# Multiplying queries and keys on VectorE straight from the projection's bank

**Profiler page.** One profiled execution on the slowest core, in us unless ns is written; L12 is line 12 of the kernel. 1 busy time (PEld: TensorE's weight loads), 2 busy tenths in 40 slices (PEclk: granted clock), 3 DMA queues, 4 the chain that ended last, 5 costly groups with the idle time before them and its releaser, 6 DMA issues.

```text
span 222.4 us, 3528 instructions; the slowest of 8 cores (217.3 to 222.4 us)
## 1 busy us (share of the span) xinstructions
PE 188.3 (85%) x1339; PEld 133.9 (60%) x1339; DVE 100.8 (45%) x263; ACT 65.8 (30%) x156; POOL 55.9 (25%) x86
## 2 busy tenths in 40 slices
PE   0588899999999999698899999965878399699992
PEld 0477788868888887476763436321852086466881
DVE  4394724657769988855153511220170031000743
ACT  2368361137242244874101250200133000000132
POOL 0165445066516475770100000000010000000123
PEclk9999969999999999999999999996599969999999
DMA  5949999960392099999967999999999999990002
GB/s 112 287 126 267 305 332 337 352 251 4 109 355 102 7 317 286 319 330 362 343 265 212 295 309 329 351 342 354 345 327 324 352 352 334 362 354 29 0 0 96
DMA packets 11449, 56.92 MB, mean 256 GB/s; under 512 B 1686, under 2 KB 3480, under 8 KB 5416
## 3 DMA queue, kind: packets, MB, share of 16 engines
q1 hardware_dynamic: 11432, 56.70, 76.8%
HBM read 56.17 MB, written 0.52 MB: 255 GB/s over the span
## 4 chain that ended last, share of the span: by engine, by line
PE 32%; DMA 30%; DVE 10%; issue 9%; POOL 8%; SPq 7%; ACT 2%; POOLq 0%; DVEq 0%; ACTq 0%
DMA slots<-in_experts 27%; PE bank L1310 4%; PE bank L1377 4%; SPq L340 4%; PE bank L1412 3%; PE bank L1229 3%; DMA wo<-in_wo 3%; POOL q L458 3%; PE bank L1186 2%; POOL small L424 2%; DVE q L827 2%; PE bank L1195 2%; SPq L343 1%; PE bank L1144 1%; PE bank L1478 1%
## 5 line engine op out<-in xcount | busy, mean ns | idle before, releaser
L1144 PE MATMUL bank<-wx 128*128 128x512 f32 (+1 forms) x114 | 26.2, 378 | 0.4 <-DVE wx L776 0.4
L1144 PEld LDWEIGHTS bank<-wx 128*128 128x128 f32 x114 | 19.3, 196 | 4.2 <-DVE wx L776 0.9
L1310 PE MATMUL bank<-cst 128*128 128x128 f32 x143 | 19.5, 278 | 0.5 <-DVE small L1039 0.5
L424 POOL TENSOR_TENSOR small<-small 128x2 f32<-128x2 f32 (+1 forms) x19 | 12.7, 668 | 26.8 <-DVE small L764 14.8
L1310 PEld LDWEIGHTS bank<-cst 128*128 128x128 f32 x143 | 16.0, 144 | 4.4 <-issue 4.2
L1377 PE MATMUL bank<-slots,hcur 128*32 128x512 f32 x144 | 16.3, 594 | 0.1
L1229 PE MATMUL bank<-wo,q 128*128 128x256 f32 x64 | 16.0, 382 | 0.2 <-DVE q L827 0.2
L1412 PE MATMUL bank<-slots,at 128*32 128x256 f32 x160 | 11.8, 410 | 5.1 <-DMA slots<-in_experts 5.1
L1013 DVE COPY g_sb<-bank 128x512 f32<-128x512 f32 x4 | 2.8, 692 | 28.2 <-PE bank L1377 28.2
L1039 DVE TENSOR_TENSOR small<-small,bank 128x8 f32<-128x8 f32 x4 | 0.7, 163 | 31.7 <-PE bank L1420 31.7
L447 POOL TENSOR_TENSOR kq<-q,kq 128x512 f32<-128x512 f32 x8 | 10.2, 1276 | 14.6 <-ACT kq L550 11.6
(11 more groups left out here) (247 smaller groups left out, 360.1 us busy)
## 6 DMA issues: line engine op xcount, KB each, us to landing
slots<-in_experts SPq DMA_DIRECT2D x27, 1024.0 KB, 20.8
over_wx<-in_experts SPq DMA_DIRECT2D x10, 1024.0 KB, 23.2
over_kq<-in_experts SPq DMA_DIRECT2D x2, 1024.0 KB, 26.2
over_val<-in_experts SPq DMA_DIRECT2D x2, 1024.0 KB, 27.6
over_st<-in_experts SPq DMA_DIRECT2D x2, 1024.0 KB, 26.8
over_th<-in_experts SPq DMA_DIRECT2D x2, 1024.0 KB, 28.2
over_q<-in_experts SPq DMA_DIRECT2D x2, 1024.0 KB, 25.3
slots<-in_wqkv SPq DMA_DIRECT2D x3, 512.0 KB, 8.2
```

What stands on the lines that cost most here:

```text
L424: return nc.gpsimd.tensor_tensor(to, of, minus_half[:, 0:to.shape[1]], ALU.pow)
L1144: ins = nc.tensor.matmul(dst, wt[:, k, cols], r[:, k], start=n == 0, stop=n == 3 * KC - 1)
L1310: nc.tensor.transpose(bank[to][:, 0:P], ident, ident)
```

**Old kernel.**

| what | value |
|---|---|
| median of 3 runs | 224.14 us (223.52 to 227.95) |
| span of the profiled execution, slowest core | 222.4 us |
| TensorE busy | 188.3 us (85%) |
| VectorE busy | 100.8 us (45%) |
| ScalarE busy | 65.8 us (30%) |
| GpSimd busy | 55.9 us (25%) |
| eight products on GpSimd, L447 | 10.2 us, 1276 ns each |
| chain that ended last | TensorE 32%, DMA 30%, VectorE 10%, issue 9%, GpSimd 8% |
| largest single link of that chain | experts' weights, DMA, 27% |

**Task.**

```python
# x: (4, 1024, 256); 8 heads of 64
h = layernorm(x)
q, k, v = h @ Wq + bq, h @ Wk + bk, h @ Wv + bv
# per position: one score per head, softmax over the heads
attn  = softmax(einsum('bhd,bhd->bh', q_t, k_t) * scale)
state = decay * state + (1 - decay) * attn[..., None] * v_t   # scan over positions
out   = q * states + sigmoid(q * aug_param)
out   = layernorm_affine(out @ Wo + bo)
x = x + layernorm(out)
# then 16 slots read all positions (attention), each passes through
# an expert of its own (256 -> 1024 -> 256, gated), and the positions read the slots
x = x + layernorm(slot_ffn(layernorm(x)))
```

**Change tried.** The key projection is no longer copied out. VectorE reads it in its bank, adds the key bias and multiplies by the query in one operation. The products get four buffers instead of two, and a semaphore of their own frees the key's bank. ScalarE loses eight operations, GpSimd eight, and VectorE gains eight at fixed places of its order.

```diff
-        ks, qk = (kq_words.rearrange("p (w a t) -> p w a t", w=2, a=2)[:, i] for i in range(2))
+        qk = kq_words.rearrange("p (c t) -> p c t", c=CH)
...
-            return (proj_out, 2 * CH * b + i + 1) if i < 2 * CH else (val_made, BJ * b + i - 2 * CH + 1)
+            if i < 2 * CH:
+                return (q_made, CH * b + i // 2 + 1) if i % 2 == 0 else (qk_made, CH * b + i // 2 + 1)
+            return val_made, BJ * b + i - 2 * CH + 1
...
-            def q_times_k(b, c):
-                n = CH * b + c
-                pool.wait_ge(proj_out, 2 * n + 2)
-
-                wait(pool, sum_done, n - 1)
-                nc.gpsimd.tensor_tensor(qk[:, c % 2], q[:, b, c], ks[:, c % 2], ALU.mult).then_inc(qk_made, 1)
...
-            rate1(0); rate1(1); wk_low(0); wk_low(1); rate1(2); q_times_k(0, 0); q_times_k(0, 1); rate1(3); wv_low()
-            q_times_k(0, 2); q_times_k(0, 3); wo_centre(); q_times_k(1, 0); q_state(0, 0); q_state(0, 1)
-            q_state(0, 2); q_times_k(1, 1); q_times_k(1, 2); q_state(0, 3); q_times_k(1, 3); rate2(0, 2); rate3(0, 2)
+            rate1(0); rate1(1); wk_low(0); wk_low(1); rate1(2); rate1(3); wv_low()
+            wo_centre(); q_state(0, 0); q_state(0, 1)
+            q_state(0, 2); q_state(0, 3); rate2(0, 2); rate3(0, 2)
...
-            def k_out(b, c):
-                p = PER * b + 2 * c + 1
-                act.wait_ge(proj_done, p + 1)
-
-                wait(act, qk_made, CH * b + c - 1)
-                nc.scalar.activation(ks[:, c % 2], bank[p % PROJ_BANKS], ACT.Identity, bias=bk_c[:, c:c + 1]).then_inc(proj_out, 1)
...
+            def q_times_k(b, c):
+                p = PER * b + 2 * c + 1
+                dve.wait_ge(proj_done, p + 1)
+                dve.wait_ge(q_made, CH * b + c + 1)
+
+                wait(dve, sum_done, CH * (b - 1) + c + 1)
+                nc.vector.scalar_tensor_tensor(out=qk[:, c], in0=bank[p % PROJ_BANKS], scalar=bk_c[:, c:c + 1], in1=q[:, b, c],
+                                               op0=ALU.add, op1=ALU.mult).then_inc(qk_made, 1)
...
-            ln1(0); wq_low(0); xn_out(0); ln1(1); x_low(0); xn_out(1); wq_low(1); rates(); x_low(1); ln1(2)
-            wo_means(); centre_rows(); ln1(3); fold_queries_out(); xn_out(2); xn_out(3); rows_low(0); x_low(2)
+            ln1(0); wq_low(0); xn_out(0); ln1(1); x_low(0); xn_out(1); wq_low(1); rates(); x_low(1)
+            q_times_k(0, 0); ln1(2); q_times_k(0, 1); wo_means(); centre_rows(); ln1(3)
+            q_times_k(0, 2); fold_queries_out(); xn_out(2); xn_out(3); q_times_k(0, 3); rows_low(0); x_low(2)
             x_low(3); softmax_centre(0); softmax_divide(0); weigh(0, 0); weigh(0, 1); weigh(0, 2); m_biases()
-            weigh(0, 3); scan(0, 0); scan(0, 1); inner(0, 0); scan(0, 2); sum_rows(); inner(0, 1); inner(0, 2)
-            rows_low(1); scan(0, 3); inner(0, 3); ln2_gain(0); ln2_gain(1); ln2_shift(0); softmax_centre(1)
+            weigh(0, 3); scan(0, 0); q_times_k(1, 0); scan(0, 1); q_times_k(1, 1); inner(0, 0); scan(0, 2); sum_rows()
+            inner(0, 1); q_times_k(1, 2); inner(0, 2); rows_low(1); scan(0, 3); q_times_k(1, 3); inner(0, 3); ln2_gain(0); ln2_gain(1); ln2_shift(0); softmax_centre(1)
...
-                ins = nc.tensor.matmul(bank[HEAD_BANK][:, at_:at_ + 2], qk[:, c % 2, j * P:(j + 1) * P], pair, start=True, stop=True)
+                ins = nc.tensor.matmul(bank[HEAD_BANK][:, at_:at_ + 2], qk[:, c, j * P:(j + 1) * P], pair, start=True, stop=True)
```

**Predicted.** TensorE was taken as the bound where the change acts; +0.7 - 0.6 + 0.7 - 0.2 + 0.2 = +0.8 us, some of which may vanish in later waits, so +0.4: 224.5 us, range 222.9 to 226.5.

**Outcome.** New time over old: 1.0559, so slower.

The changed kernel took 236.41 us (median of 5 runs, 235.61 to 237.09) against 224.38 us for the kernel before beside it. The ratio is 1.0559, with a 95% interval of 1.0483 to 1.0634: slower by 5.6%, where 224.5 us was forecast.

The account below looks back on a forecast made before the run.

Parts of the forecast that it names:

- The bound where the change acts: Projection stages: TensorE busy throughout 41.0 to 57.3 and 62.5 to 79.0 us; shifts there reach the end roughly one to one.
- The price of eight products on VectorE: Eight added VectorE operations at 0.69 us each, 5.5 us of work, counting only where TensorE waits for something behind them.
- The delay by the product for chunk 1: Block 0: this product comes ahead of the means of the output weights, which start when their DMA lands: +0.7 us.
- The 0.2 us for a later query copy: ScalarE's later query copy may cost a little ahead of the first output projection: +0.2 us, an estimate.
- The gain from a quiet GpSimd: Block 0: 4-column operation from 0.78 to 0.2 us, -0.6; block 1: combining operation undisturbed, 0.18 us wait gone, -0.2.
- the product for chunk 2 stands ahead of the folded queries: +0.7: Block 0: this VectorE product delays the folded queries, for which TensorE already waits 0.58 us: +0.7 us.
- The rival forecast: VectorE freed from GpSimd and block 1's shorter path outrun two delays; waits of 0.58 and 0.18 us go: 222.9 us.

**Why the prediction was wrong.**

**Outcome and cause.** The forecast was no change, 224.5 us; it came to 236.41 us, 5.6% slower. The cause is a collision, in the first projection block, between VectorE's second write of the folded queries (a small product that TensorE waits for) and GpSimd's 2.33 us subtraction of the value weights. A new key-query product of 0.74 us ahead of that write let the subtraction begin first. The write then took 2.31 us instead of 0.29 us, TensorE stood idle for 2.3 to 3.6 us ahead of the fold (its matmuls on those queries) instead of at most 1.0, and its granted clock fell from 2.4 to 1.2 GHz, on four cores until 47.3 to 48.5 us. On two of the eight cores the first write was already caught, and the second was held by GpSimd's next long operation, the centring of the output weights, for 1.72 us. With that product alone moved behind the fold, and all eight still on VectorE, the kernel took 223.6 us beside 225.4 us for the one before.

**The bound where the change acts: right.** The prediction said that TensorE bounds these stages and that a shift passes through to the end one to one. The slowest core's experts started 9.6 us later (125.7 against 116.1 us) and its span grew by 12.1 us. The rest lies after 203 us, late in the experts' stage, where this core's clock was low once more: three groups of matmuls took 1.94, 1.94 and 2.52 us instead of 1.06, 1.07 and 1.53, 2.7 us in all. This followed a wait of 2.45 us for the experts' weights, where the kernel before waited 1.10. In the one profile of each kernel, over 1 us of low clock after 184 us stood on none of the eight cores before and on seven with the change; with the product moved behind the fold it stood on one, with TensorE's idle time filled on six. Why it comes was not tested.

**The price of eight products on VectorE: right.** They were put at 0.69 us each, free unless TensorE waits behind them; they took about 0.75 us. With the collision avoided, their cost is not measurable (ratio 0.9974, interval 0.9926 to 1.0022).

**The delay by the product for chunk 1: too large, without effect.** It was put at +0.7 us, ahead of the means of the output weights; it began at 19.93 us, and the means began at 20.60 instead of 20.53 us, where they had waited for their DMA before: 0.07 us late. The 0.2 us for a later query copy ahead of the first output projection did not show either: TensorE did not wait there.

**The gain from a quiet GpSimd: right, as far as it went.** The 4-column operation went from 0.78 to 0.17 us, the combining operation was no longer stretched to 1.77 us, and the 0.18 us wait before the last output projection of the first block was gone.

**The step that failed: "the product for chunk 2 stands ahead of the folded queries: +0.7".** The delay of the request was counted, and nothing else. It had two consequences that were not in the sum.

1. Which engine comes first. Before, the second write was asked for at 26.04 us and GpSimd's subtraction began at 26.39 us: a lead of 0.35 us, less than the 0.74 us that was put ahead. The evidence was at hand, in the row of 1.77 us that the prediction itself used, but it was read only as a cost that the change would take away. The long subtraction stays on GpSimd, and it was never asked what else would now run beside it. With the collision left in and TensorE's idle time filled with 24 useless transposes, the kernel took 228.2 us beside 225.4 us, a ratio of 1.0159: about 3.6 us for the late fold and whatever else is left. The first expert matmul came 2.1 us later than before in the mean of the cores; the slowest core of that profile also had a low clock late in the kernel (0.50 from 208 to 212 us), which may be the rest.

2. TensorE's clock. The sum took a wait as its own length. Between the kernel with the idle time filled (1.0159) and the change (1.0559) lie 4.0%, about 9 us, and the filled kernel had a clock of 1.00 on every core from 28 to 48 us. A wait of some 3 us cost three times its length again.

In the first point the rows bear out the Trainium skill. Its page "SBUF — State Buffer", section "Who interferes with whom", says that a VectorE instruction with two SBUF inputs contends with a GpSimd instruction that reads SBUF, and that the order of issue decides which of the two blocks. The write has two SBUF inputs, and held it ended 0.15 us after the subtraction. In the second they do so in part. The Trainium skill's page "TensorE: Matmul & The Clock Gate", section "What's actually happening", says that "the default state is throttled, and activity releases the throttle". Here the clock fell near the end of the idle time or shortly after it, at 28.1 us on the slowest core, 0.4 us before TensorE had work again. It came back only after TensorE had been busy again, but on four cores that took 18 to 20 us of work without a gap.

**The proof in the other direction.** The kernel before, with one extra VectorE operation of 0.75 us ahead of the folded queries that read one operand from a bank, and nothing of the change, took 234.5 us beside 226.0 us: a ratio of 1.0362, interval 1.0205 to 1.0519. Its slowest core reached the experts at 126.6 us, as late as the change's 125.7. The change lost somewhat more (1.0559, from 1.0483 to 1.0634), and no run shows whether its other parts add to the collision. The same operation with both operands in SBUF cost nothing (ratio 1.0032), because it held GpSimd in its turn and so kept the old order of the two.

**The rival forecast** of a faster kernel, 222.9 us, by a quiet GpSimd outrunning two small delays, was wrong as well. The chance of a loss of over 2% was put at 0.06, because the only losses looked for were lengths of single operations.

**What stays open.** Why the clock stayed low until 47.3 to 48.5 us on four cores and came back at 35.0 to 35.5 us on the other four, with TensorE busy without a gap on all of them once it had work again, was not found. Nor does the length of the idle time alone tell which core loses the clock: with the extra bank-reading operation in the kernel before, one core idled 0.92 us and kept 2.4 GHz, another idled 1.49 us and ran at 1.2 GHz from 28 to 44 us.

**What to carry to other kernels.**

Before an operation is put into VectorE's or GpSimd's fixed order, look in the timeline at what the other engine starts within the next microsecond: if a short operation that TensorE waits for leads a long one by less than what is added, the short one may take the length of the long one. Put the addition behind the short operation, or let the long one wait for it. And where a change can lengthen one of TensorE's waits to several microseconds, price the clock beside the wait, on the core where it is worst.

**What the hardware showed that was not expected.**

- Whether VectorE and GpSimd hold each other depended on where the operands lay. Beside the same 2.3 to 2.5 us GpSimd subtraction, VectorE's product with one operand in a bank took 0.75 us, its undisturbed time, and a 16-column addition out of a bank 0.23 us. A 128-column product of two operands in SBUF went from 0.29 to 2.31 us, and a scaling of 256 columns from SBUF into SBUF from 0.41 to 2.47 us.
- It works both ways: a VectorE operation with both operands in SBUF stretched GpSimd's 0.69 us power (an operation on 2 columns) to 1.06 us, and that decided a race worth some 3% of the kernel.
- On the slowest cores a lead of 0.03 us one way and 0.13 us the other stood beside 234.5 and 225.2 us, in two kernels that differ in the operands of one VectorE operation and a wait ahead of it.
- After 3.6 us of idle time TensorE ran at 1.2 GHz for 20 us (28.5 to 48.5 us on core 3) while it was busy without a gap. Filled with 24 useless transposes (2.78 us), nearly the same idle time left the clock at 1.00 on all eight cores from 28 to 48 us.
